# Expert rows in blocks of 128 and 64 rows on even halves of the tiles, and the second attention's normalisations moved from VectorE to ScalarE

## The chip, the core and the metric

The kernel runs on one core of a Trainium2 chip. The core has a matrix engine (TensorE, PE in the rows; PEld is its weight load), a vector engine (VectorE, DVE), an activation engine (ScalarE, ACT), a general engine that also issues indirect transfers (GpSimd, POOL) and a queue engine that issues plain transfers (SyncE, SP). The metric is the device time of one launch in microseconds (us), as a median of several runs. A profiled execution gives a trace of every instruction.

## What is computed

The input x is 64 sequences of 64 rows of 256 numbers; as rows it is 4096 x 256, kept as 32 tiles of 128 rows. Two layers follow each other, each with a gated cross attention to a context of 64 rows per sequence and a gated feed-forward part. In short:

```
x = x + tanh(g_xattn[0]) * attention0(layernorm(x), ctx, ctx)     # 32 heads of 8
x = x + tanh(g_ffn[0])   * experts(layernorm(x))                  # 64 experts of 64, top 8 of each row, and a shared expert
x = x + tanh(g_xattn[1]) * (attention1(layernorm(x), ctx, ctx) @ Wc.T + bc)   # 16 heads of 16
x = x + tanh(g_ffn[1])   * mlp_fp8(layernorm(x))                  # scaled by the largest magnitude of the whole input
```

The experts give, for each row n, the sum over its 8 best experts e of w[n,e] * (silu(gate_e x_n) * up_e x_n) @ down_e. The last part divides its input by the largest magnitude in the whole normalised array, so it can't start before the last row is normalised.

## The kernel before, in words

Everything is written by hand, engine by engine: each engine has its own program, and semaphores join them. There is no scheduler; the order in the code is the order on the engine.

**Stages.** First attention, tile by tile; routing, which normalises each tile, ranks its rows within their experts, and has POOL scatter each tile's rows to DRAM (`xs`), 8 indirect transfers a tile, one for each chosen expert (L767); the experts; the second attention; the fp8 part in two passes.

**Halves and groups.** The 32 tiles of x are two halves, the first 14 tiles and the last 18 (`HALF`). In each half an expert's rows lie together in `xs`, padded to blocks of 128 rows. A half of n tiles can need up to 8n + 63 blocks, rounded up to groups of four (`GT`): 44 groups in the first half (`NG`) and 52 in the second, 96 in all (`NGG`). A table `TAB`, made on VectorE and TensorE after the last tile is routed, tells for each block its expert and its first row.

**One group g.** SP fetches its four blocks (`fetch`, L593, 128 KB each) into one of two buffers `RAW`, after TensorE has turned the rows of group g - 2 out of it; TensorE turns the blocks (L1819), multiplies them with the gate and up weights of the block's expert (`gate_up`, six products of 128 columns per block, L1745), ScalarE takes silu, VectorE multiplies and splits into high and low halves (L1471, L1487, L1500, L1501), and TensorE multiplies with the down weights (`down`, L1848 and L1849). ScalarE and VectorE each copy half of the result to `YS` (L950, L1494), and SP stores 512 KB to `ys` (`store`, L599). In SP's program a group's turn is fetch(g + 3), then store(g - 1).

**What the halves are for.** SP issues the first fetch when all transfers of the first half's tiles have landed (`sent`). While the first half's groups run, POOL scatters the second half's rows; while the second half's groups run, POOL gathers the first half's results back (L744), eight transfers a tile, and VectorE adds each, weighted, to x (`combine`, L1453), spread evenly over the groups from NG + 8 on. Beside the first groups VectorE also works out the rows' own places and weights (`beside`). The second half's gathers and sums lie in the second attention, steps 1 to 25 or so.

**The second attention** is a software pipeline: at step t each engine works on tiles from t + 4 down to t - 4. VectorE takes the mean and variance of tile t + 4 before attention and of tile t - 3 after it; POOL makes 1/sqrt(variance + eps) of both (`deviations`, L663 and L665), between its gathers; at the next step VectorE waits for POOL (`rs2`) and normalises both tiles (L1010), then takes the largest magnitude of each row of the second (L1168) and the next means. ScalarE does exponentials (L814) and copies out of PSUM.

## Time and profile before

| | |
|---|---|
| median of 3 runs | 1257.56 us (1254.81 to 1261.38) |
| profiled execution, its own time | 1257.9 us |
| its span, first to last instruction | 1256.0 us |
| VectorE busy | 1048.0 us (83%) |
| TensorE busy | 899.3 us (72%) |
| GpSimd busy | 725.2 us (58%) |
| ScalarE busy | 702.9 us (56%) |
| transfers | 221.50 MB, mean 176 GB/s |
| TensorE's clock over the span | 0.865 of full |

No engine is busy throughout, and an engine's share is a mean over stages that have different limits, so the table doesn't tell what a stage waits for. Read it with the stages: the first attention ends at about 203 us, routing's scatter holds back the experts until 364 us, the first half's groups run to about 571 us, the second half's to 808 us, the second attention to 1086 us, and the fp8 part to the end.

### The profile page before, as it was taken

Reading aid. Unit: us, or ns where it says so; the run is one execution under the profiler, and the core shown is the slowest. Engines: PE = TensorE matmul, PEld = TensorE weight load, DVE = VectorE, ACT = ScalarE, POOL = GpSimd, SP = SyncE. Lnnn points to the kernel's source line nnn. Section 1 sums busy time; section 2 is a strip of 40 time slices with the busy share of each in tenths; the row PEclk is TensorE's granted clock in tenths of the full one; section 3 lists DMA queues with packets and bytes.
Section 4 is the critical chain, followed back from the end, with each engine's and each line's share of the span. In section 5 each row is a group of like instructions: output and inputs, shape, how many; then the busy total and the mean of one; then the engine's idle time right before and its main releaser. Section 6 shows DMA issues by size and latency. Waiting matters only on the chain. (4 is left out here: it accounts for less than half of the span.)

```text
span 1256.0 us, 31315 instructions
## 1 busy us (share of the span) xinstructions
PE 899.3 (72%) x9394; PEld 641.0 (51%) x9394; DVE 1048.0 (83%) x2645; ACT 702.9 (56%) x1370; POOL 725.2 (58%) x800
## 2 busy tenths in 40 slices
PE   5789984465527877788687877667787778676675
PEld 3455552343326766777576766535555556322343
DVE  6789998988818888897799999858987778598998
ACT  4689994455316565565456655435454545426763
POOL 3567764777777777745266654268887772290000
PEclk9899996555559999999899999878898999799888
DMA  5977772222249999998899999693233330000011
GB/s 132 270 239 230 225 220 69 89 97 97 101 163 303 349 318 342 341 312 278 256 299 321 318 311 310 197 180 87 79 91 91 92 95 18 1 0 1 34 50 50
DMA packets 198114, 221.50 MB, mean 176 GB/s; under 512 B 44957, under 2 KB 176862, under 8 KB 197726
## 3 DMA queue, kind: packets, MB, share of 16 engines
q1 hardware_dynamic: 173406, 152.72, 39.2%
q0 software_dynamic: 24576, 67.14, 16.7%
q8 instruction: 68, 1.11, 0.4%
q14 instruction: 64, 0.52, 0.1%
HBM read 114.66 MB, written 105.12 MB: 175 GB/s over the span
## 5 line engine op out<-in xcount | busy, mean ns | idle before, releaser
L1745 PE MATMUL bank<-arena,region 128*128 128x128 f16 x2496 | 230.1, 231 | 2.2 <-DVE arena L1471 1.8
L767 POOL DMA_INDIRECT xs<-V x176 | 177.6, 1009 | 66.5 <-issue 50.6
L1819 PE MATMUL bank<-arena 128*128 128x128 f16 x1536 | 154.5, 226 | 72.5 <-DMA arena<-xs 72.3
L1745 PEld LDWEIGHTS bank<-arena,region 128*128 (+1 forms) x2496 | 176.2, 104 | 9.1 <-issue 3.0
L1819 PEld LDWEIGHTS bank<-arena 128*128 128x128 f16 x1536 | 104.3, 101 | 81.7 <-DMA arena<-xs 81.6
L929 ACT COPY arena<-bank 128x1024 f16<-128x1024 f16 x96 | 96.8, 1008 | 75.6 <-PE bank L1819 74.7
L814 ACT ACTIVATE arena<-bank 128x512 f32<-128x512 f32 x192 | 108.2, 606 | 48.1 <-PE bank L1629 47.6
L1076 DVE TENSOR_REDUCE arena<-bank 128x8 f32<-128x512 f32 x192 | 122.6, 679 | 12.1 <-PE bank L1615 10.2
L944 ACT CAST arena<-arena 64x512 f16<-64x512 f32 x96 | 59.3, 618 | 130.7 <-DVE arena L1487 129.7
L1848 PE MATMUL bank<-region,arena 128*128 x384 | 93.4, 282 | 45.6 <-DVE arena L1501 29.6
L744 POOL DMA_INDIRECT arena<-ys,idx x88 | 88.7, 1008 | 54.1 <-DVE x L1453 27.3
L1471 DVE COPY arena<-bank 128x1024 f16<-128x1024 f16 x96 | 65.5, 682 | 61.3 <-PE bank L1819 60.8
L744 POOL DMA_INDIRECT region<-ys,idx x96 | 96.2, 1002 | 27.2 <-issue 27.1
L744 POOL DMA_INDIRECT V<-ys,idx x72 | 74.6, 1036 | 48.0 <-DVE x L1453 27.8
L1643 PE MATMUL bank<-arena 128*32 128x256 f32 (+1 forms) x768 | 72.8, 398 | 41.0 <-DVE arena L1088 39.0
L767 POOL DMA_INDIRECT xs<-arena,V x80 | 80.1, 1001 | 25.6 <-issue 21.3
L1879 PE MATMUL bank<-region 128*128 (+1 forms) x256 | 69.0, 399 | 34.1 <-ACT arena L984 19.6
L1849 PE MATMUL bank<-region,arena 128*128 x384 | 92.4, 279 | 0.0
L1629 PE MATMUL bank<-arena,KDS 32*128 32x256 f32 (+1 forms) x768 | 79.8, 431 | 0.7 <-ACT arena L836 0.4
L1848 PEld LDWEIGHTS bank<-region,arena 128*128 128x128 f16 x384 | 38.4, 100 | 66.1 <-issue 60.9
L1494 DVE COPY arena<-bank 128x512 f32<-128x512 f32 x96 | 66.4, 691 | 6.7 <-PE bank L1849 3.7
L1487 DVE TENSOR_TENSOR arena<-bank,arena 64x512 f32<-64x512 f32 x96 | 66.5, 693 | 4.1 <-ACT arena L940 0.5
(232 smaller groups left out, 2283.8 us busy)
## 6 DMA issues: line engine op xcount, KB each, us to landing
arena<-xs SPq DMA_DIRECT2D x384, 128.0 KB
ys<-arena SPq DMA_DIRECT2D x96, 512.0 KB
xs<-idx SPq DMA_DIRECT2D x52, 256.0 KB, 3.1
arena<-in_wpairs SPq DMA_DIRECT2D x32, 256.0 KB, 2.8
arena<-in_wpairs SPq DMA_DIRECT2D x64, 128.0 KB, 3.0
out<-arena SPq DMA_DIRECT2D x16, 256.0 KB, 2.2
xs<-idx SPq DMA_DIRECT2D x8, 384.0 KB, 3.6
xs<-V POOLq DMA_INDIRECT x176
```

The lines of the kernel that those rows point to most:

```text
L744: pool.indirect_dma_start(SLOTS[half_of(t)][t % NSLOT][:, k * H:(k + 1) * H], None, ys[half_of(t)], bass.IndirectOffsetOnAxis(ap=idx[:, t, ...
L767: pool.indirect_dma_start(xs[half_of(t)], bass.IndirectOffsetOnAxis(ap=at_row[:, t, n % 8:n % 8 + 1], axis=0), ROW[t % NROW], None).then_i ...
L814: act.activation(EX[4 * j + n], bank[4 + n], ACT.Exp, scale=d ** -0.5).then_inc(a["ex_ready"], 1)
L929: act.copy(XTP[g % 2][:, 0:2], tpm[0]).then_inc(R_["xt"], 1)
L1076: dve.tensor_reduce(XG[q][:, gp * 2 * gpu:(gp + 1) * 2 * gpu, :].rearrange("p g (m w) -> p g m w", w=rp)[:, :, r * n:(r + 1) * n, 2 * d:2 ...
L1629: mm = pe.matmul(bank[4 + n][:, b * 256:(b + 1) * 256], KD[q][rows, b, :], Q2[q % 2][rows, :, b * S:(b + 1) * S], start=True, stop=True)
L1643: mm = pe.matmul(bank[1][n * cg:(n + 1) * cg, b * 256:(b + 1) * 256], VD[j][:, b, n * cg:(n + 1) * cg], EX[4 * j + n][:, b * 256:(b + 1) * ...
L1745: mm = pe.matmul(o, lhs(a, w, k), rhs(a, w, k), start=(n == 0), stop=(n == 3 * KT - 1))
L1819: mm = pe.transpose(tpm[q // 2][:, q % 2, m, :], RAW[g % 2][:, q, m * P:(m + 1) * P], rcv("ident"))
L1848: pe.matmul(o, IH[j][:, q, :], wx, start=True, stop=False)
L1849: mm = pe.matmul(o, IL[j][:, q, :], wx, start=False, stop=True)
L1879: mm = pe.matmul(bank[at][:, :], WF8[:, k, f * P:(f + 1) * P], X8[:, k, bass.ds(c * CH, CH)], start=(k == 0), stop=(k == KT - 1))
```

## The change

**Blocks of two sizes.** The halves become 16 and 16 tiles. In each half 96 blocks keep 128 rows (`NPAIRED`), handed to the experts in turn until they are used up; what is left is cut into 128 blocks of 64 rows (`NSINGLE`). A group holds four blocks of 128 or eight of 64, in either case 512 rows: 24 groups of the first kind and 16 of the second per half, 40 in all, mixed about three to two by `ORDER`. So there are 80 groups where there were 96. A group of the second kind has eight transfers of 64 KB where the first has four of 128 KB, eight weight sets, and on TensorE 12 products of 64 columns per 128 rows in `gate_up` where there were 6 of 128, and four products in `down` where there were two (all 128 rows with the second expert, then the first 64 rows again with the first). The table, the rows' own places and the keys of the weights take more small VectorE operations.

**Second attention.** ScalarE normalises both tiles, as the first thing of its step; POOL makes for it a third and a fourth operation per step, minus the mean and its product with 1/sqrt; VectorE drops both normalisations and takes the row magnitudes one step later.

The diff, cut to its core:

```diff
-HALF = (14, 18)
+HALF = (16, 16)
...
+SUB = P // 2
+NPAIRED = (16 * HT - E) // 2
+NSINGLE = -(-(16 * HT + E - 1 - 2 * NPAIRED) // (2 * GT)) * 2 * GT
+TMAX = NPAIRED + NSINGLE
+NGA, NGB = NPAIRED // GT, NSINGLE // (2 * GT)
+NG = NGA + NGB
+NGG = NHALF * NG
+ORDER = sorted([(0, n) for n in range(NGA)] + [(1, n) for n in range(NGB)], key=lambda kn: (kn[1] + 0.5) / (NGA, NGB)[kn[0]])
...
-NROW = 25
+NROW = 23
...
         def group_at(g):
 
-            return int(g >= NG), (g - NG if g >= NG else g) * GT
+            kind, n = ORDER[g % NG]
+            return g // NG, kind, NPAIRED * kind + GT * (1 + kind) * n, GT * (1 + kind)
+
+        def group_rows(g):
+
+            kind, n = ORDER[g % NG]
+            return (NGA * kind + n) * GT * P
+
+        def fetched(g):
+
+            return 16 * sum(group_at(i)[3] for i in range(g % 4, g + 1, 4))
...
             def fetch(g):
                 v = rows(g)
+                h, kind, a, n = group_at(g)
                 for q in range(GT):
                     if g >= 2 and q % 2 == 0:
                         sp.wait_ge(R_["tp"], NT + 2 * (g - 2) + q // 2 + 1)
-                    sp.dma_start(RAW[g % 2][:, q, :], xs[group_at(g)[0]][bass.ds(v[q], P), :]).then_inc(d_xr[g % 4], 16)
+                    if kind == 0:
+                        sp.dma_start(RAW[g % 2][:, q, :], xs[h][bass.ds(v[q], P), :]).then_inc(d_xr[g % 4], 16)
+                    else:
+                        for s in range(2):
+                            sp.dma_start(RAW[g % 2][s * SUB:(s + 1) * SUB, q, :], xs[h][bass.ds(v[2 * q + s], SUB), :]).then_inc(d_xr[g % 4], 16)
 
             def store(g):
                 sp.wait_ge(M["ye"], g + 1)
                 sp.wait_ge(M["ya"], g + 1)
...
+                if inside(t + 2):
+                    pool.wait_ge(LNA["out"], STAT_BASE[2] + t + 3)
+                if inside(t - 5):
+                    pool.wait_ge(LND["out"], t - 4)
+                pool.tensor_tensor(away[:, at, :], mv[:, at, 0:1], minus[:, :].unsqueeze(1).to_broadcast([P, k, 1]), ALU.mult).then_inc(ve2, 1)
+                pool.wait_ge(ve2, 3 * n - 2)
+                pool.tensor_tensor(rs[:, at, :], ve[:, at, :], neghalf[:, :].unsqueeze(1).to_broadcast([P, k, 1]), ALU.pow).then_inc(ve2, 1)
+                pool.wait_ge(ve2, 3 * n)
+                pool.tensor_tensor(away[:, at, :], away[:, at, :], rs[:, at, :], ALU.mult).then_inc(rs2, 1)
...
+                def normed(dst, src, n, l):
+                    act.activation(dst, src, ACT.Identity, bias=away[:, n, :], scale=rs[:, n, :]).then_inc(l["out"], 1)
...
+                    if layer == 1 and t + 4 >= 1 and inside(t + 3):
+                        act.wait_ge(rs2, t + 4)
+                        normed(XG[(q + 3) % NXG].rearrange("p g (n w) -> p g n w", n=npair)[:, :, :, 0:2 * d].rearrange("p g n (k d) -> p g n k d", d=d),
+                               tile_x(t + 3).rearrange("p (n k g d) -> p g n k d", n=npair, g=G, d=d), 1 - j, LNA)
+                    if layer == 1 and inside(t - 4):
+                        act.wait_ge(rs2, t + 4)
+                        if past(t, 6):
+                            act.wait_ge(F["tp_ready"], t - 5)
+                            act.wait_ge(F["am_done"], t - 5)
+                        normed(XD[j], tile_x(t - 4), 2 + j, LND)
...
+                def largest_of(t, j):
+                    dve.wait_ge(LND["out"], t + 1)
+                    dve.tensor_reduce(AM[:, bass.ds(t, 1)], XD[j], AX.X, ALU.max, apply_absolute_value=True).then_inc(F["am_done"], 1)
...
-                    if t + 4 >= 1 and (inside(t + 3) or inside(t - 4)):
-                        dve.wait_ge(rs2, t + 4)
-                    if inside(t - 4):
-
-                        if past(t, 6):
-                            dve.wait_ge(F["tp_ready"], t - 5)
-                        norm(t - 4, 2 + j, 3, XD[j], tile_x(t - 4))
-                    if inside(t + 3):
-                        query(t + 3, 1 - j, (q + 3) % NXG)
-                    if inside(t - 4):
-                        dve.wait_ge(LND["out"], t - 3)
-                        dve.tensor_reduce(AM[:, bass.ds(t - 4, 1)], XD[j], AX.X, ALU.max, apply_absolute_value=True).then_inc(F["am_done"], 1)
+                    if inside(t - 5):
+                        largest_of(t - 5, 1 - j)
                     sums_within(t, 4)
+                    if t + 3 >= 1 and (inside(t + 4) or inside(t - 3)):
+                        dve.wait_ge(rs2, t + 3)
                     if inside(t - 3):
...
-                own = P1[:, FROM[h]:FROM[h + 1], :]
-                dve.scalar_tensor_tensor(own, OFF[:, h:h + 1, :].to_broadcast([P, HALF[h], E]), float(P), own, ALU.mult, ALU.add).then_inc(M["ix"], 1)
+                for n in range(2):
+                    own, k = P1[:, FROM[h] + 8 * n:FROM[h] + 8 * n + 8, :], 8 * h + 4 * n
+                    if k:
+                        dve.wait_ge(M["ix"], k)
+                    dve.scalar_tensor_tensor(own, OFF[:, h:h + 1, :].to_broadcast([P, 8, E]), float(P), own, ALU.mult, ALU.add).then_inc(M["ix"], 1)
+                    dve.wait_ge(M["ix"], k + 1)
+                    dve.scalar_tensor_tensor(LATER, TEND[:, h:h + 1, :].to_broadcast([P, 8, E]), float(P), own, ALU.mult, ALU.is_lt).then_inc(M["ix"], 1)
+                    dve.wait_ge(M["ix"], k + 2)
+                    dve.tensor_tensor(LATER, LATER, DELTA[:, h:h + 1, :].to_broadcast([P, 8, E]), ALU.mult).then_inc(M["ix"], 1)
+                    dve.wait_ge(M["ix"], k + 3)
+                    dve.scalar_tensor_tensor(own, LATER, float(P), own, ALU.mult, ALU.add).then_inc(M["ix"], 1)
...
+                dve.scalar_tensor_tensor(EB, P1[:, t:t + 2, :], float(NPAIRED * P), EB, ALU.is_gt, ALU.add).then_inc(M["key"], 1)
...
-                wx = RW[:, bass.ds(v[q], 1), :].rearrange("p a w -> p (a w)")
-                split(gub[j][:, q * P:(q + 1) * P], lambda a, w, k: wx[:, w * SW + k * P:w * SW + (k + 1) * P],
-                      lambda a, w, k: XTP[j][:, q, a * KT + k, :]).then_inc(M["gu"], 1)
+                parts = len(v) // GT
+                for s in range(parts):
+                    part = slice(s * P // parts, (s + 1) * P // parts)
+                    wx = RW[:, bass.ds(v[parts * q + s], 1), :].rearrange("p a w -> p (a w)")
+                    mm = split(gub[j][:, q * P + part.start:q * P + part.stop], lambda a, w, k: wx[:, w * SW + k * P:w * SW + (k + 1) * P],
+                               lambda a, w, k: XTP[j][:, q, a * KT + k, part])
...
-                    wx = RW[:, bass.ds(v[q], 1), KT * P:SW].rearrange("p a w -> p (a w)")
-                    o = yb[j][q // 2][:, q % 2, :]
-                    pe.matmul(o, IH[j][:, q, :], wx, start=True, stop=False)
-                    mm = pe.matmul(o, IL[j][:, q, :], wx, start=False, stop=True)
+                    parts = len(v) // GT
+                    wx = [RW[:, bass.ds(v[parts * q + s], 1), KT * P:SW].rearrange("p a w -> p (a w)") for s in range(parts)]
+                    for s in reversed(range(parts)):
+                        part = slice(0, (s + 1) * P // parts)
+                        o = yb[j][q // 2][part, q % 2, :]
+                        pe.matmul(o, IH[j][:, q, part], wx[s], start=True, stop=False)
+                        mm = pe.matmul(o, IL[j][:, q, part], wx[s], start=False, stop=True)
```

SP's program in the first half, between two stores (the names are the transfer's target and source, then partitions x elements). Before, a group is:

```order
L599 DMA ys<-arena 128x4x256
L584 TENSOR_LOAD arena
L593 ISA
L593 DMA arena<-xs 128x512
L593 ISA
L593 DMA arena<-xs 128x512
L593 ISA
L593 DMA arena<-xs 128x512
L593 ISA
L593 DMA arena<-xs 128x512
L599 DMA ys<-arena 128x4x256
```

After, the start of a group of 64-row blocks is below; the last two rows come eight times in all before the next store.

```order
L622 DMA ys<-arena 128x4x256
L602 TENSOR_LOAD arena
L616 ISA
L616 DMA arena<-xs 64x512
L616 ISA
L616 DMA arena<-xs 64x512
```

Eight transfers now stand where four stood, in two groups of five.

POOL's program in the second attention, one step between the gathers (`region` is the slot of a gather). Before:

```order
L744 DMA region<-ys,idx 128x256
L663 TENSOR_TENSOR ve<-mv,epsilon 128x2
L665 TENSOR_TENSOR rs<-ve,neghalf 128x2
L744 DMA region<-ys,idx 128x256
L744 DMA region<-ys,idx 128x256
```

After:

```order
L774 DMA region<-ys,idx 128x256
L686 TENSOR_TENSOR ve<-mv,epsilon 128x2
L691 TENSOR_TENSOR away<-mv,minus 128x2
L693 TENSOR_TENSOR rs<-ve,neghalf 128x2
L695 TENSOR_TENSOR away<-away,rs 128x2
L774 DMA region<-ys,idx 128x256
```

Two operations are added, both in front of the release of `rs2`.

ScalarE's program in the second attention, one step. Before it began with an exponential; after, with the two normalisations:

```order
L847 ACTIVATE arena<-x,away,rs 128x8x32
L847 ACTIVATE arena<-x,away,rs 128x256
L844 ACTIVATE arena<-bank 128x512
L869 CAST arena<-bank 128x512
L844 ACTIVATE arena<-bank 128x512
L875 COPY arena<-bank 128x512
```

The first exponential (L844) now stands behind the wait for POOL.

## Rows read from the trace of the kernel before

**Rows 1.** Busy time of each engine by stretch, clock and transfers, whole stages.

```profile
core 0: us, PE busy (x) PEld busy (x) DVE busy (x) ACT busy (x) POOL busy (x), PEclk, DMA share, GB/s
...
364.00:571.00 207.00, 162.49 (x2185) 144.13 (x2186) 171.40 (x407) 120.13 (x179) 143.86 (x143) 0.95 0.96 321
571.00:808.00 237.00, 180.47 (x2424) 159.04 (x2423) 207.94 (x388) 135.52 (x205) 119.97 (x123) 0.96 0.90 288
...
912.00:1052.00 140.00, 110.50 (x946) 76.25 (x944) 114.99 (x327) 71.17 (x162) 104.35 (x122) 0.93 0.30 86
```

**Rows 2.** POOL in order of time, the last scatters of the first half.

```profile
359.45 0.96 POOL L767 DMA_INDIRECT xs<-arena,V  x1 [0.30 <-issue]
360.72 0.96 POOL L767 DMA_INDIRECT xs<-arena,V  x1 [0.30 <-issue]
```

**Rows 3.** SP in order of time, the first fetches of the experts' rows.

```profile
364.16 15.11 SPq L593 DMA_DIRECT2D arena<-xs  x20
```

**Rows 4.** VectorE in order of time, its first operation after the table.

```profile
370.29 0.69 DVE L1471 COPY arena<-bank 128x1024 f16<-128x1024 f16 x1 [23.41 <-PE bank L1819]
```

**Rows 5.** One VectorE line, once a group: first half's window, then second's.

```profile
L1487 DVE TENSOR_TENSOR arena<-bank,arena x44: 692/693/694, 376.4 to 566.2; 64x512 f32<-64x512 f32 x44
...
L1487 DVE TENSOR_TENSOR arena<-bank,arena x52: 692/693/694, 570.6 to 803.8; 64x512 f32<-64x512 f32 x52
```

**Rows 6.** Transfers from 400 to 550 us: packets, MB, share of 16 engines' time.

```profile
q1 hardware_dynamic: 37041, 35.19, 72.2%
q0 software_dynamic: 5487, 14.97, 26.2%
```

**Rows 7.** TensorE in order of time during routing, at half clock.

```profile
301.01 0.52 PE L1745 MATMUL bank<-arena 128*128 128x65 f16 x6 [0.68 <-ACT arena L881]
301.33 0.83 PE L1745 MATMUL bank<-arena,region 128*128 128x128 f16 x6
```

**Rows 8.** TensorE in order of time within one group of the experts.

```profile
399.55 0.50 PE L1745 MATMUL bank<-arena,region 128*128 128x128 f16 x6
399.89 0.39 PE L1819 MATMUL bank<-arena 128*128 128x128 f16 x4
...
400.98 0.28 PE L1848 MATMUL bank<-region,arena 128*128 x1
401.10 0.27 PE L1849 MATMUL bank<-region,arena 128*128 x1
```

**Rows 9.** SP in order of time, two groups of the experts.

```profile
383.45 2.07 SPq L593 DMA_DIRECT2D arena<-xs  x4
...
395.60 0.43 SPq L599 DMA_DIRECT2D ys<-arena  x1
396.59 2.73 SPq L593 DMA_DIRECT2D arena<-xs  x4
```

**Rows 10.** VectorE's sums in the second half's groups, by line.

```profile
L1453 DVE SCALAR_TENSOR_TENSOR x<-V,arena,x 128x256 f32<-128x256 f32 x72 | 34.3, 477 | 1.0
```

**Rows 11.** Who waited for whom, second half's groups: total us, times, longest.

```profile
PE bank L1819 <- DMA arena<-xs: 24.3, 22, 5.4
...
PE bank L1848 <- DVE arena L1501: 22.9, 31, 2.9
```

**Rows 12.** POOL by line from 912 to 1029 us, in the second attention.

```profile
L744 POOL DMA_INDIRECT region<-ys,idx x48 | 48.2, 1004 | 13.6 <-issue 13.5
L744 POOL DMA_INDIRECT arena<-ys,idx x30 | 30.3, 1010 | 8.4 <-issue 8.1 <-DVE x L1453 0.3
L665 POOL TENSOR_TENSOR rs<-ve,neghalf 128x2 f32<-128x2 f32 x15 | 11.4, 761 | 1.2
L663 POOL TENSOR_TENSOR ve<-mv,epsilon 128x2 f32<-128x2 f32 x15 | 3.9, 258 | 0.3
```

**Rows 13.** The chain that ended last, from 852 to 1052 us, by line.

```profile
by line: POOL region L744 34.8%; issue 23.0%; POOL arena L744 13.5%; POOL rs L665 9.2%; DVE x L1453 4.4%; POOL ve L663 3.8%; DVE st L995 1.8%; DVE arena L1076 1.8%; DVE arena L1010 1.6%; DMA region<-ys,idx 1.5%; DVE mv L998 0.9%; DVE AM L11
```

**Rows 14.** VectorE's normalisations in the second attention, 808 to 1086 us.

```profile
L1010 DVE TENSOR_SCALAR arena<-x,mv,rs 128x256 f32<-128x256 f32 x63 | 23.7, 409 | 18.0 <-POOL rs L665 18.0
```

More of the change, by code:

```diff
@@ L589, in fetch @@
                 v = rows(g)
+                h, kind, a, n = group_at(g)
                 for q in range(GT):
@@ L858, in step @@
                         weight_magnitudes(t - 4)
-                sweep(act, step, LAST[layer], 12 if layer else 4)
+                if layer == 0:
+                    sweep(act, step, LAST[layer])
+                else:
+                    for t in range(-3, LAST[layer] + 1):
+                        step(t, t % NKD)
             attention(0, A[0])
@@ L1307, in _ @@
             dve.wait_ge(R_["table"], NHALF)
+            dve.tensor_reduce(npr[0:E], GTC[0:E].rearrange("p h (n two) -> p h n two", two=2)[:, :, :, 1], AX.X, ALU.add).then_inc(R_["table"], 1)
             dve.tensor_reduce(ntw[0:E], GTC[0:E], AX.X, ALU.add).then_inc(R_["table"], 1)
             dve.wait_ge(R_["table"], NHALF + 1)
-            dve.tensor_copy(ntf[0:E], ntw[0:E]).then_inc(R_["table"], 1)
-            dve.tensor_scalar(ntf128[0:E], ntw[0:E], float(P), None, ALU.mult).then_inc(R_["table"], 1)
@@ L1319, in _ @@
[L1319 to L1321 removed]
+            dve.tensor_scalar(offc[0:E], offc[0:E], float(NPAIRED), None, ALU.min).then_inc(R_["table"], 1)
+            dve.wait_ge(R_["table"], NHALF + 7)
+            dve.tensor_tensor(take[0:E], endc[0:E], offc[0:E], ALU.subtract).then_inc(R_["table"], 1)
+            dve.wait_ge(R_["table"], NHALF + 8)
@@ new lines, in _ @@
+            dve.scalar_tensor_tensor(rest[0:E], take[0:E], -2.0, ntw[0:E], ALU.mult, ALU.add).then_inc(R_["table"], 1)
+            dve.tensor_copy(takef[0:E], take[0:E]).then_inc(R_["table"], 1)
+            dve.wait_ge(R_["table"], NHALF + 9)
+            dve.tensor_copy(restf[0:E], rest[0:E]).then_inc(R_["table"], 1)
+            dve.tensor_scalar(half_rest[0:E], rest[0:E], 0.5, None, ALU.mult).then_inc(R_["table"], 1)
+            for h in range(NHALF):
+                dve.tensor_scalar(AT[0:E, h, 0:NPAIRED], tcv("tix")[0:E, 0:NPAIRED], endc[0:E, h:h + 1], None, ALU.is_ge).then_inc(R_["table"], 1)
+                dve.tensor_scalar(AB[0:E, h, 0:NPAIRED], tcv("tix")[0:E, 0:NPAIRED], offc[0:E, h:h + 1], None, ALU.is_ge).then_inc(R_["table"], 1)
@@ new lines, in _ @@
+            dve.tensor_scalar(takef128[0:E], take[0:E], float(P), None, ALU.mult).then_inc(R_["table"], 1)
+            dve.tensor_scalar(restf64[0:E], rest[0:E], float(SUB), None, ALU.mult).then_inc(R_["table"], 1)
+            dve.scalar_tensor_tensor(padb[0:E], take[0:E], -float(P), padf[0:E], ALU.mult, ALU.add).then_inc(R_["table"], 1)
+            dve.wait_ge(R_["est"], 2)
+            dve.tensor_copy(gend[0:E], bank[4][0:E, NHALF:2 * NHALF]).then_inc(R_["table"], 1)
+            dve.tensor_tensor(gstart[0:E], bank[4][0:E, NHALF:2 * NHALF], rest[0:E], ALU.subtract).then_inc(R_["table"], 1)
@@ L1325, in _ @@
+            dve.wait_ge(R_["table"], 5 * NHALF + 17)
             dve.tensor_tensor(OH[0:E], AB[0:E], AT[0:E], ALU.subtract).then_inc(R_["table"], 1)
-            dve.wait_ge(R_["est"], 3)
+            sums = lambda n: bank[5][:, n * NHALF * E:(n + 1) * NHALF * E].rearrange("p (h e) -> p h e", h=NHALF)
+            dve.tensor_tensor(OFF, sums(0), rcv("base").unsqueeze(1).to_broadcast([P, NHALF, E]), ALU.subtract).then_inc(R_["table"], 1)
+            dve.tensor_copy(TEND, sums(1)).then_inc(R_["table"], 1)
@@ L1327, in _ @@
+            dve.wait_ge(R_["table"], 5 * NHALF + 20)
+            dve.scalar_tensor_tensor(DELTA, sums(2), float(NPAIRED), TEND, ALU.add, ALU.subtract).then_inc(R_["table"], 1)
+            dve.wait_ge(R_["est"], 4)
             for h in range(NHALF):
@@ L1396, in shares @@
             def shares(n):
-                step = 2 ** 23 + 2 ** 22
+                step = (2 ** 23 + 2 ** 22) / E
                 if n == 0:
@@ L1798, in _ @@
             for h in range(NHALF):
-                o = bank[7][0:1, h * TMAX:(h + 1) * TMAX]
-                pe.matmul(o, ntf128[0:E, h:h + 1], AT[0:E, h, :], start=True, stop=False)
-                mm = pe.matmul(o, padf[0:E, h:h + 1], OH[0:E, h, :], start=False, stop=True)
+                for at, step, own in ((slice(0, NPAIRED), takef128, padf), (slice(NPAIRED, TMAX), restf64, padb)):
+                    o = bank[7][0:1, h * TMAX + at.start:h * TMAX + at.stop]
+                    pe.matmul(o, step[0:E, h:h + 1], AT[0:E, h, at], start=True, stop=False)
+                    mm = pe.matmul(o, own[0:E, h:h + 1], OH[0:E, h, at], start=False, stop=True)
             mm.then_inc(R_["est"], 1)
```

154 lines of the change are left out of this document (80 added, 74 removed).

## The prediction

> **What bounds the kernel now.** I read the table of stretches first [rows 1]. From 364 to 571 us, the first half's groups, the transfer engines are 0.96 busy and no compute engine is over 0.83 (VectorE, 171.4 of 207): this stage runs at the pace of its transfers. From 571 to 808 us, the second half's groups, transfers are still at 0.90, but VectorE is now at 207.9 of 237, because it also sums the first half's results. The waits agree: TensorE waited about as long for rows to land (24.3 us) as for VectorE's split into high and low (22.9 us, 31 times) [rows 11]. From 912 to 1052 us no engine is full in that table, VectorE at 115 of 140 and POOL at 104; there the chain decides, and the chain from 852 to 1052 us is POOL's gathers with their issue, and its two small operations: 34.8 + 23.0 + 13.5 + 9.2 + 3.8 = 84% [rows 13]. VectorE's normalisations wait 18.0 us for those small operations [rows 14]. Between routing and the groups there is a gap: VectorE ends its last operation for the table at 346.9 us and idles 23.4 us, until the first rows are there and turned, at 370.3 [rows 4]. SP's first fetch is at 364.2 us [rows 3], just behind the first half's last scatter, the 112th of POOL's scatters, which began at 360.7 us [rows 2].
>
> **Start of the groups: +20.3 us.** SP waits for the scatters of the first half, now 16 tiles and not 14: 16 scatters more. Two that follow each other begin at 359.45 and 360.72, 1.27 us apart [rows 2], so 16 x 1.27 = 20.3. Nothing covers it; all engines but POOL idle. The table itself gets 19 more small operations and one more round to TensorE. At no more than the 0.69 us of a 512-column operation [rows 5] that is 13 us at most. It lies in a gap of 17.3 us (346.9 to 364.2) that grows to 37, so it costs nothing; without the cover it would cost those 13.
>
> **First half's groups: -8 us.** Before, 44 groups from 376.4 to 570.6 (the second window's first): 194.2 us, 4.41 each [rows 5]. Now there are 40. What can hold a group:
>
> Transfers. In 150 us the plain queue moved 35.19 MB in 72.2% of the time, 3.08 us per MB, the indirect one 14.97 MB in 26.2%, 2.63 us per MB [rows 6]. A group moves 1.05 MB (four fetches of 131 KB, a store of 524 KB), 3.23 us; a scatter 0.131 MB, 0.345 us. Bytes per group don't change, and 128 scatters of the second half now lie beside 40 groups: 40 x 3.23 + 128 x 0.345 = 173 us, 4.34 each. That is the floor.
>
> TensorE. Six products of 128 columns, start to start of the block behind them, take 0.34 us, 56 ns each, and a product of the down part 0.11 to 0.12 us [rows 8]. A group of 128-row blocks is 24 + 16 turns at 56 ns and 8 at 0.11: 3.1 us. A group of 64-row blocks has 48 products of 64 columns, 16 turns and 16 down products. The price of 64 columns at full clock isn't in the trace. During routing six products of 65 columns with weights of their own take 0.32 us, 54 ns, at half clock, where 128 columns take twice that [rows 7]: there the columns set the pace, not the weights. So 27 ns if columns still set it at full clock, 54 if something fixed does: 1.3 or 2.6 us, and 4.0 or 5.3 us for the group. I take the middle, 4.6. The Trainium skill (TensorE: Matmul & The Clock Gate, Wait — 56ns, not 53.3ns?) puts the floor of short matmuls at about 25 ns, and by that rule the group would take 4.0 us; no run here shows it.
>
> SP. Four fetches took 2.07 us when nothing held them and 2.73 with waits; from the store before them to the first fetch is 0.99 us [rows 9]. So a group is 3.1 us of SP at the least, and with four fetches more, their issue priced by count and not by bytes, 5.2 us.
>
> Three light groups to two heavy ones average 3.9 us on TensorE, SP or VectorE, below 4.34, but only two row buffers lie between SP and TensorE, so a heavy group's 5.2 or 5.3 isn't spread fully. Between 4.34 (all spread) and (3 x 4.41 + 2 x 5.3)/5 = 4.77 (nothing spread) I take 4.55, for 182 us, and 4 us for the rows' own places in groups 0 and 1 (16 operations of 512 columns like the 0.69 us of L1487 [rows 5] where there were two, partly beside other work). 186 against 194.2. The bounds are 173 and 40 x 4.77 + 4 = 195.
>
> **Second half's groups: -24 us.** 52 groups in 237 us [rows 1]. VectorE was busy 207.9, of which 112 sums at 0.477 us [rows 10] are 53.4; the other 154.5 are 2.97 us a group. Now 40 x 2.97 + 128 x 0.477 = 180 us. With the old idle time of 29 us that is 209. The sums now fall four to a group on 32 groups, 2.97 + 1.91 = 4.9 us of VectorE; POOL gathers four a group at about 1.29 us [rows 12], 5.2 us; transfers need 3.23 + 4 x 0.345 = 4.6. Three engines near 5 us leave less room for the heavy groups, so I add 4: 213. Bounds: 190, if VectorE's idle mostly goes, and 229, if each of the 16 heavy groups takes 1 us more than that.
>
> **Second attention: -6 us.** Of the second half's gathers 16 go: each is 100.5/78 = 1.29 us of POOL with its issue [rows 12], -20.6. POOL gets two operations more per step, like L663, 0.26 us and 0.02 before it: 0.56 on some 25 steps that have gathers, +14. Sum -6.6. VectorE loses 63 normalisations of 0.41 us [rows 14] and 16 sums, some 33 us, but it isn't the chain there, so this is worth nothing but slack. ScalarE gains 64 operations, at VectorE's 0.41 us each 26 us; at 71 of 140 us [rows 1] it has room. What waits longer is queued behind them: exponentials and the copy for the next maxima, and TensorE and VectorE behind those. The maxima that hang on that copy are VectorE's of the next step but one after the means that POOL waited for, so a whole step of about 8 us (117 us for 15 [rows 12]) covers it. If that cover were gone the two operations' 0.8 us would show in each of 25 steps, +20. Bounds: -20 and +14.
>
> First attention, routing's own pace, and the fp8 part keep their work: 0.
>
> **Sum.** +20.3 - 8 - 24 - 6 = -18 (rounded), from the profiled execution's own 1257.9 us (span 1256.0 and 1.9 around it): 1240 us. The median of the runs, 1257.56, is 0.3 below that execution, so 1240 stands for the median too.
>
> **Rivals.**
> (a) The heavy groups cost more and the kernel gets slower. Place: the 32 groups of 64-row blocks, at SP's eight fetches and TensorE's doubled products. If they take 6.3 us and not about 5.3, and the light ones can't go below 4.5, that is 32 x 1.0 = 32 us: 1272. For it: two buffers only, and the store stands in SP's queue behind the fetches. Against it: SP and TensorE each have slack in the other three groups. It decides from 18/32 = 0.55 us per heavy group on. Chance 0.13.
> (b) Transfers to 64 partitions run at half the rate. Then a heavy group's 0.52 MB of fetches takes 3.2 and not 1.6 us of transfer time: first half 173 + 16 x 1.6 = 199, second about 10 us more, with the waits of the late rows some 5: 1240 + 13 + 10 + 5 = 1268. The Trainium skill (SBUF — State Buffer, Door 1: The DMA port swizzle) says so: 64 neighbouring partitions reach only half of the ports. No row here prices such a transfer by itself; two that follow each other go to both halves of the partitions, and stores lie between. Chance 0.10.
> (c) Heavy groups are cheap (27 ns per product, SP hidden): 176 and 203 us in the two halves, and POOL's added operations lie partly in its issue gaps, -10: 1257.9 + 20.3 - 18 - 34 - 10 = 1216. Chance 0.18.
> (d) The second attention gains nothing: POOL's chain gets longer by its two operations and by locked moments beside VectorE, or ScalarE becomes part of it. +10 there where I took -6: 1256, no change. Chance 0.13.
> The forecast itself, 1226 to 1254, has 0.46.
>
> **Range and chances.** 1212 to 1274 leaves out the far ends of (a) and (c), about 2 in 10. A measurement here tells 0.5%, 6.3 us, from no change. Faster than 1251: all of (c) and most of the forecast, 0.62. Within: the forecast's upper end and (d), 0.15. Slower: (a) and (b), 0.23.
>
> **What would show it.** First fetch at about 384 us, not 364; 80 instances of the silu product, 40 of them over about 186 us from the first on, then 213; from 400 us on the transfers' share still at 0.95 or more in the first half (if it drops to 0.85 and TensorE or SP waits, (a) is right; if the share stays at 1.0 with fewer GB/s, (b)); in the second attention POOL still the chain, steps of about 7.8 us where they were 8.3, ScalarE busy some 26 us more and VectorE 30 less. The prediction is wrong if the groups' pace differs by over 0.4 us from 4.55 and 5.3, or if VectorE's steps there now end on ScalarE.

## The result and the profile after

The changed kernel is slower: 1291.84 us median of 10 runs (1288.06 to 1303.53) against 1262.24 of 10 for the kernel before beside it, ratio 1.0243 [1.0205, 1.0281]. The forecast was 1240. The profiled execution took 1295.67 us, its span is 1293.8.

Set side by side by the events that bound each stage (first fetch; the once-a-group silu product; the fp8 part's first magnitude), the profiled executions differ so, in us:

| stage | before | after | change | forecast |
|---|---|---|---|---|
| start to first fetch | 364.2 | 384.4 | +20.2 | +20.3 |
| first fetch to first silu product | 12.2 | 14.7 | +2.5 | 0 |
| first half's groups | 194.2 | 224.5 | +30.3 | -8 |
| second half's groups, first to last product | 233.2 | 224.6 | -8.6 | -24 |
| last product to fp8 part | 285.4 | 275.5 | -9.9 | -6 |
| fp8 part | 166.8 | 170.0 | +3.2 | 0 |

So the groups carry the miss: 449 us where 399 (186 and 213) were forecast. The fp8 part wasn't changed; its profile took 166.8 us where TensorE's mean granted clock over the last 168 us was 0.87 or 0.88 (before, eight_small) and 170 us where it was 0.80 to 0.84 (the changed kernel, attn_only, both_light), so its 3.2 us go with the clock of the execution and not with the change. The rows of the silu product give the two halves their bounds (40 each, as forecast); a group now takes 5.61 and 5.76 us, where [rows 5] gave 4.41 and 4.57. Both differ by over 0.4 us from the 4.55 and 5.3 that the prediction set as its test.

```profile
L1564 DVE TENSOR_TENSOR arena<-bank,arena x40: 692/693/694, 399.1 to 617.3; 64x512 f32<-64x512 f32 x40
L1564 DVE TENSOR_TENSOR arena<-bank,arena x40: 692/693/694, 623.6 to 848.2; 64x512 f32<-64x512 f32 x40
```

The table of stretches answers to [rows 1] (columns as there). In the first half the transfers fell from 0.96 to 0.78 busy and from 321 to 250 GB/s, and VectorE from 171 of 207 us to 169 of 240. Nothing in it is full any more: the sign that the prediction had written down for its rival (a), provided that TensorE or SyncE waits.

```profile
384.00:624.00 240.00, 197.91 (x2502) 151.32 (x2503) 169.06 (x401) 111.52 (x163) 126.57 (x127) 0.93 0.78 250
624.00:850.00 226.00, 190.23 (x2356) 142.06 (x2356) 178.43 (x354) 105.40 (x156) 130.80 (x139) 0.95 0.82 255
```

SyncE in order of time over a 128-row group, a 64-row group, and one more of each. It goes from fetches to store to fetches; what lies between a store and the next fetch is its load of the table's entries, not a wait.

```profile
499.70 2.94 SPq L613 DMA_DIRECT2D arena<-xs  x4
503.06 0.38 SPq L622 DMA_DIRECT2D ys<-arena  x1
504.30 5.67 SPq L616 DMA_DIRECT2D arena<-xs  x8
510.07 0.54 SPq L622 DMA_DIRECT2D ys<-arena  x1
511.55 2.42 SPq L613 DMA_DIRECT2D arena<-xs  x4
514.08 0.41 SPq L622 DMA_DIRECT2D ys<-arena  x1
```

TensorE in the same stretch; the answer to [rows 8]. A 64-row group's block of 12 products and four turns (a turn is the transposing of the next group's rows) starts at 503.55, the next at 504.69 (1.1 us; a 128-row block behind it goes from 507.30 to 507.86). Its down products come in pairs 0.32 to 0.34 us apart, two pairs a block.

```profile
503.55 1.09 PE L1822 MATMUL bank<-arena,region 128*128 128x64 f16 x12
504.47 0.39 PE L1903 MATMUL bank<-arena 128*128 128x128 f16 x4
504.69 1.00 PE L1822 MATMUL bank<-arena,region 128*128 128x64 f16 x12
505.53 0.39 PE L1903 MATMUL bank<-arena 128*128 128x128 f16 x4
...
507.30 0.50 PE L1822 MATMUL bank<-arena,region 128*128 128x128 f16 x6
507.63 0.39 PE L1903 MATMUL bank<-arena 128*128 128x128 f16 x4
507.86 0.58 PE L1822 MATMUL bank<-arena,region 128*128 128x128 f16 x6
...
510.45 0.30 PE L1939 MATMUL bank<-region,arena 128*64 x1
510.59 0.27 PE L1940 MATMUL bank<-region,arena 128*64 x1
510.79 0.28 PE L1939 MATMUL bank<-region,arena 128*128 x1
510.91 0.27 PE L1940 MATMUL bank<-region,arena 128*128 x1
511.11 0.30 PE L1939 MATMUL bank<-region,arena 128*64 x1
```

Averaged over all groups (TensorE's time from the start of one group's gate and up products to the start of the next's; gate and up with turns + wait before down + down + last step; the down part behind a group's gate and up is that of the group before, and each part is averaged by kind), a 128-row group holds TensorE 2.91 + 0.72 + 0.81 + 0.11 = 4.55 us and a 64-row group 4.19 + 0.46 + 2.59 + 0.20 = 7.44. The prediction had 4.6, and 5.3 at most.

Why 1.1 us a block, when the products themselves can follow each other at 28 to 30 ns? One line's instructions from 440 to 600 us tell: beside the products and their weight loads TensorE's own sequencer has 663 address operations, one for every weight whose place depends on the expert: four in a block of 128 rows, eight in a block of two experts. Where nothing else holds it they start 124 ns apart: eight of them from 503.93 to 504.80 us (the second view) are seven steps in 0.87 us. One takes 46 ns; the trace doesn't tell what fills the rest. 8 x 0.124 = 0.99 us.

```profile
L1822 PE MATMUL bank<-arena,region x992: 192/203/261, 440.8 to 600.0; 128*128 128x64 f16 x114, 128*128 128x128 f16 x85
L1822 PEldq FUSED_REGOPS  x663: 46/46/46, 440.5 to 599.9; - x166
```

```profile
L1822 PEldq FUSED_REGOPS  x8: 46/46/46, 503.9 to 504.8; - x8
```

Theory P, then: TensorE holds the groups, through the 64-row groups' address operations (sharp form) or doubled products (blunt form). Theory S: SyncE does, through the issue of eight fetches. Theory N: transfers to 64 partitions are slow, the prediction's rival (b).

### The profile page after: what moved, and what is told of

It is laid out like the page before. It is cut to its first block, busy times and chain, and to the rows that moved or that the text cites. A ratio compares the mean times of both kernels' runs of the same rounds, so it can differ in the third digit from the quotient of the medians.

```text
span 1293.8 us, 32071 instructions
## 1 busy us (share of the span) xinstructions
PE 943.6 (73%) x9659; PEld 628.6 (49%) x9659; DVE 998.5 (77%) x2549; ACT 688.4 (53%) x1370; POOL 724.1 (56%) x879
## 4 chain that ended last, share of the span: by engine, by line
DVE 23%; issue 16%; POOL 15%; PE 15%; SPq 13%; DMA 12%; ACT 7%; DVEq 0%; POOLq 0%; ACTq 0%
SPq L616 6%; POOL region L774 4%; DMA arena<-in_wpairs 4%; DVE arena L1645 3%; DMA arena<-xs 3%; PE bank L1822 3%; PE bank L1939 3%; POOL arena L774 2%; DVE HM L1613 2%; ACT arena L844 2%; DVE arena L1643 2%; POOL V L774 2%; POOL xs L797 2%; SPq L613 2%; PE bank L1903 2%
## 5 line engine op out<-in xcount | busy, mean ns | idle before, releaser
L1822 PE MATMUL bank<-arena,region 128*128 128x64 f16 (+1 forms) x2880 | 240.0, 218 | 3.8 <-DVE arena L1548 2.8
L797 POOL DMA_INDIRECT xs<-V x192 | 192.0, 1000 | 71.0 <-issue 55.5
L1822 PEld LDWEIGHTS bank<-arena,region 128*128 (+1 forms) x2880 | 186.8, 103 | 26.3 <-issue 12.4
L1903 PE MATMUL bank<-arena 128*128 128x128 f16 x1280 | 130.0, 228 | 77.9 <-DMA arena<-xs 77.6
L1939 PE MATMUL bank<-region,arena 128*128 x448 | 123.5, 292 | 35.5 <-issue 20.9
L976 ACT COPY arena<-bank 128x1024 f16<-128x1024 f16 x80 | 80.8, 1010 | 114.7 <-PE bank L1903 109.7
L1903 PEld LDWEIGHTS bank<-arena 128*128 128x128 f16 x1280 | 85.4, 102 | 82.5 <-DMA arena<-xs 82.4
L1940 PE MATMUL bank<-region,arena 128*128 x448 | 119.3, 283 | 0.0
L844 ACT ACTIVATE arena<-bank 128x512 f32<-128x512 f32 x192 | 107.7, 602 | 11.2 <-PE bank L1706 11.1
L1571 DVE COPY arena<-bank 128x512 f32<-128x512 f32 x80 | 55.3, 692 | 36.6 <-PE bank L1940 34.9
L1720 PE MATMUL bank<-arena 128*32 128x256 f32 (+1 forms) x768 | 72.0, 397 | 11.7 <-DVE arena L1135 10.1
L797 POOL DMA_INDIRECT xs<-arena,V x64 | 62.9, 982 | 19.5 <-issue 17.7
L1758 PE MATMUL bank<-cst,arena 128*128 128x128 f32 x256 | 44.9, 302 | 35.6 <-ACT arena L869 31.7
```

Source lines behind the costliest of these rows:

```text
L797: pool.indirect_dma_start(xs[half_of(t)], bass.IndirectOffsetOnAxis(ap=at_row[:, t, n % 8:n % 8 + 1], axis=0), ROW[t % NROW], None).then_i ...
L844: act.activation(EX[4 * j + n], bank[4 + n], ACT.Exp, scale=d ** -0.5).then_inc(a["ex_ready"], 1)
L976: act.copy(XTP[g % 2][:, 0:2], tpm[0]).then_inc(R_["xt"], 1)
L1822: mm = pe.matmul(o, lhs(a, w, k), rhs(a, w, k), start=(n == 0), stop=(n == 3 * KT - 1))
L1903: mm = pe.transpose(tpm[q // 2][:, q % 2, m, :], RAW[g % 2][:, q, m * P:(m + 1) * P], rcv("ident"))
L1939: pe.matmul(o, IH[j][:, q, part], wx[s], start=True, stop=False)
```

## The experiments

All ratios are to the kernel before, run beside each; by the same measure the changed kernel is 1.0243.

**fetch4: SyncE relieved, TensorE not.** 64-row groups fetch four whole blocks of the other kind.

```diff
-                    if kind == 0:
-                        sp.dma_start(RAW[g % 2][:, q, :], xs[h][bass.ds(v[q], P), :]).then_inc(d_xr[g % 4], 16)
-                    else:
-                        for s in range(2):
-                            sp.dma_start(RAW[g % 2][s * SUB:(s + 1) * SUB, q, :], xs[h][bass.ds(v[2 * q + s], SUB), :]).then_inc(d_xr[g % 4], 16)
+                    if True:
+                        sp.dma_start(RAW[g % 2][:, q, :], xs[h][bass.ds(v[q * (1 + kind)], P), :]).then_inc(d_xr[g % 4], 16)
...
```

> This run leaves out the right rows: each 64-row group (32 of 80) fetches four whole blocks of 128 rows in place of eight half blocks, and works on them as before; bytes, TensorE's products and their order are those of the changed kernel (median 1291.8 us; 449 us from the first to the last silu product). Theory P (TensorE): a 64-row group takes 7.4 us because TensorE's sequencer computes 40 weight addresses for it at 0.124 us each and its down products come at 0.61 us a block, so fewer fetches help little: 1265 to 1290 us. Theory S (SyncE's issue): eight fetches at 0.65 us and more make SyncE late, so a 64-row group falls to what a 128-row group takes, 4.6 us: 32 x 2.8 = 90 us less, about 1200 us. Theory N (transfers to 64 partitions are slow): the same, about 1200 us.

Measured: 1265.15 us, 1.0003 [0.9976, 1.0030]. That is just inside P's range and far from the 1200 of S and N. SyncE now waits, three times as long as in the changed kernel (waits of SyncE from 384 to 850 us, first of the changed kernel, then of this one; L620 stands before the store and waits for the results' copy):

```profile
SPq L620 <- ACT arena L997: 47.8, 22, 5.7
```

```profile
SPq L620 <- ACT arena L997: 138.8, 74, 5.9
```

A 64-row group still holds TensorE 7.36 us, a 128-row group 3.99: (3 x 3.99 + 2 x 7.36)/5 = 5.34, and the halves went at 5.25 and 5.38. These two must agree, since TensorE's waits are counted in; what tells that TensorE is the bound here is that rows hardly hold it any more. Its waits for rows from 400 to 800 us, first of the changed kernel, then of this one:

```profile
PE bank L1903 <- DMA arena<-xs: 30.2, 22, 3.9
```

```profile
PE bank L1903 <- DMA arena<-xs: 3.3, 2, 2.9
```

**pe_light: TensorE relieved, SyncE not.**

```diff
-                parts = len(v) // GT
+                parts, v = 1, v[::len(v) // GT]
```

(in gate_up and in down alike.)

> This run leaves out half of the experts' weights: in each 64-row group TensorE uses the first expert's weights for all 128 rows of a block, so it has the 24 gate and up products, 8 down products and 20 address computations of a 128-row group; the eight fetches stay. Theory P: the 64-row group falls from 7.4 us towards 4.6, at most 90 us less: 1200 to 1230 us. Theories S and N: SyncE's eight fetches or their transfers still set the pace, so within 15 us of the changed kernel, 1277 to 1300 us.

Measured: 1277.25 us, 1.0101 [1.0066, 1.0136]: at the edge of what S and N expected, 14.6 us below the changed kernel. TensorE now waits for rows, 84.3 us from 400 to 800 us:

```profile
PE bank L1903 <- DMA arena<-xs: 84.3, 50, 5.5
```

SyncE's timeline, store to store, is 3.76 us for a 128-row group (454.81 to 458.57), 7.68 for the 64-row one behind it, then 3.72 and 3.99:

```profile
454.81 0.53 SPq L622 DMA_DIRECT2D ys<-arena  x1
455.86 2.60 SPq L613 DMA_DIRECT2D arena<-xs  x4
458.57 0.42 SPq L622 DMA_DIRECT2D ys<-arena  x1
460.04 6.11 SPq L616 DMA_DIRECT2D arena<-xs  x8
466.25 0.53 SPq L622 DMA_DIRECT2D ys<-arena  x1
467.29 2.59 SPq L613 DMA_DIRECT2D arena<-xs  x4
469.97 0.38 SPq L622 DMA_DIRECT2D ys<-arena  x1
471.25 2.59 SPq L613 DMA_DIRECT2D arena<-xs  x4
473.96 0.40 SPq L622 DMA_DIRECT2D ys<-arena  x1
```

Over all cycles of this run in which SyncE doesn't wait before the store, the means are 3.85 us (31 of 128-row groups) and 7.19 (30 of 64-row groups; the 7.68 above is a long one): (3 x 3.85 + 2 x 7.19)/5 = 5.19, and the halves went at 5.43 and 5.48. So SyncE sets most of the pace here; it waits for the results' copy 43.3 of the 466 us.

**both_light: both relieved.** The two edits together.

> This run leaves out the right rows and half of the weights: 64-row groups fetch four whole blocks and TensorE does for them what it does for a 128-row group, so that 80 groups of one kind are left, with the changed kernel's start, tables and second attention. All theories: 80 groups at 4.45 us = 356 us in place of 449, about 1200 us. If the groups stay above 5 us here, none of the three is the cause, and the start of the groups (own places, scatters) or the stores have to be looked at.

Measured: 1231.34 us, 0.9722 [0.9662, 0.9781]. The groups take 4.74 and 5.12 us, with the transfers' share back at 0.92 (405 to 590 us; 0.81 in the changed kernel). So 5.2 per cent of the time is the price of the 64-row groups, and all of it goes only when both engines are relieved: SyncE alone gives back 2.4, TensorE alone 1.4. My 1200 was too low: it used 4.45 us for all 80 groups; the first half has the own places, and the second the gathers.

**fixed_rows and fetch4_fixed: address operations or products?** All 64 products stay, the weights' places are fixed.

```diff
-                    wx = RW[:, bass.ds(v[parts * q + s], 1), :].rearrange("p a w -> p (a w)")
+                    at = bass.ds(v[q], 1) if parts == 1 else slice(parts * q + s, parts * q + s + 1)
+                    wx = RW[:, at, :].rearrange("p a w -> p (a w)")
```

(down alike). First with the eight fetches:

> This run leaves out the choice of expert in the 64-row groups: their products take fixed weights, so all 48 gate and up products and 16 down products stay as they are, and only the 40 address computations of each such group go. Theory P in its sharp form (it is the address computations, not the products): the gate and up stage of a 64-row group falls from 4.05 us towards the 2.2 us of a 128-row group, 32 x 1.5 to 1.9 = 48 to 60 us less, 1232 to 1245 us. Theory P in its blunt form (it is the doubled products): within 15 us of the changed kernel. Theories S and N: the same as the changed kernel within 10 us.

Measured: 1282.34 us, 1.0135 [1.0072, 1.0199]: 9.5 us below the changed kernel, which is inside what the blunt form and S and N expected, and far from the sharp form's. Taken alone it would speak against the address operations. The trace says why it doesn't. The gate and up part of a 64-row group fell from 4.19 to 3.20 us, but that of a 128-row group rose from 2.91 to 3.73, and TensorE's waits for rows from 400 to 800 us rose from 30.2 to 62.8: SyncE took the gain. So it was run again with four fetches:

> This run leaves out the right rows and the choice of expert in the 64-row groups: they fetch four whole blocks (as fetch4, 1265 us), and their doubled products take fixed weights, so TensorE has all 64 products of such a group and none of its 40 address computations. If the computations are TensorE's price (sharp form): near both_light, 1231 to 1240 us. If the doubled products are (blunt form): near fetch4, 1255 to 1267 us. The down products, which came at 0.61 us a block with and without computations, should keep it from reaching both_light entirely: 1240 to 1250 is what I expect.

Measured: 1240.58 us, 0.9810 [0.9767, 0.9854], in the range that I gave. From fetch4's 1.0003 the address operations alone take 1.9 per cent; the doubled products take the other 0.9 down to both_light, or a little more, since both_light has 20 address operations in such a group and this run none. A 64-row group's block now starts 0.58 us before the next, and the 12 products themselves take 0.36:

```profile
464.55 0.52 PE L1822 MATMUL bank<-arena,region 128*128 128x64 f16 x12
464.91 0.39 PE L1903 MATMUL bank<-arena 128*128 128x128 f16 x4
465.13 0.51 PE L1822 MATMUL bank<-arena,region 128*128 128x64 f16 x12
465.48 0.39 PE L1903 MATMUL bank<-arena 128*128 128x128 f16 x4
```

Its down part stays at 2.65 us, so that is not a matter of addresses.

**pe_light_act: half of the fetches issued by ScalarE.** On pe_light, rows 64 to 127 of each block.

```diff
-                        for s in range(2):
+                        for s in range(2 if g < 3 else 1):
...
+                act.wait_ge(R_["tp"], NT + 2 * (g - 2) + half + 1)
+                for q in (2 * half, 2 * half + 1):
+                    act.dma_start(RAW[g % 2][SUB:P, q, :], xs[h][bass.ds(starts[g][2 * q + 1], SUB), :]).then_inc(d_xr[g % 4], 16)
...
```

> This run leaves out half of the experts' weights as pe_light does (1277 us), and of the eight fetches of a 64-row group from the fourth group on, ScalarE's queue issues four (rows 64 to 127 of each block); SyncE is left with four. Transfers, bytes and partitions are those of pe_light. Theory S (SyncE's issue): near both_light, 1231 to 1245 us. Theory N (narrow transfers are slow, whoever issues them): stays at 1270 to 1280 us. ScalarE's own time, four issues of about 0.7 us and eight registers in a group, may give some of it back.

Measured: 1251.37 us, 0.9885 [0.9840, 0.9929]. Between the two: the same transfers from two queues give back 2.2 of the 3.8 per cent. S, but not S alone, or ScalarE's own time.

**eight_small.** Four whole blocks, and four transfers of 64 bytes each beside them.

```diff
...
+                    if kind:
+                        sp.dma_start(scrap[g * GT + q:g * GT + q + 1, :], xs[h][bass.ds(v[2 * q + 1], 1), 0:32]).then_inc(d_xr[g % 4], 16)
...
```

> This run leaves out what both_light leaves out (1231 us, right rows and half of the weights of the 64-row groups), and SyncE issues four more transfers in each such group, of 64 bytes each, to a place that nothing reads; TensorE waits for all eight. Bytes are those of both_light, the count of issues that of pe_light (1277 us). Theory S (it is the count of issues on SyncE): 1260 to 1280 us if a small transfer takes SyncE the 0.65 us of a large one. Theory N (it is the half blocks' transfers themselves): 1231 to 1240 us.

Measured: 1421.93 us, 1.125 [1.1189, 1.1311], outside both. The test failed as a test: TensorE waited for the small transfers themselves, so it says nothing of the count of issues.

```profile
PE bank L1906 <- DMA scrap<-xs: 71.8, 9, 10.1
```

**eight_wide.** In its place: eight fetches to all 128 partitions, half the columns each.

```diff
...
+                    for s in range(1 + kind):
+                        part = slice(s * XW // (1 + kind), (s + 1) * XW // (1 + kind))
+                        sp.dma_start(RAW[g % 2][:, q, part], xs[h][bass.ds(v[q * (1 + kind)], P), part]).then_inc(d_xr[g % 4], 16)
...
```

> This run leaves out what both_light leaves out (ratio 0.972: right rows and half of the weights of the 64-row groups), but each of the four whole blocks of such a group is fetched in two transfers of 128 partitions and half the columns: eight issues of 64 KB, as in pe_light (ratio 1.010), with no transfer to 64 partitions. SyncE took at least 0.468 us to issue a transfer to 64 partitions and 0.332 for one to 128. If the price is the count alone: near pe_light, 1.004 to 1.012 (1268 to 1278 us). If it is the 64-partition form, in issue or transfer: near both_light, 0.972 to 0.982 (1228 to 1240 us). With the issue at 0.33 + 0.19 us each I expect between: 4.2 us of SyncE where pe_light has 5.3, ratio 0.985 to 0.995. Packets are half as long here, which could cost transfers something of its own.

Measured: 1256.68 us, 0.9915 [0.9886, 0.9944], in my range. The count, with its halved packets, takes half of SyncE's price (1.9 per cent above both_light), the 64-partition form the other half. Where in the transfer that half lies is told by two views. The issue: SyncE needs 468 ns at the least for one to 64 partitions, 332 for one to 128 (issues from 440 to 610 us, the changed kernel):

```profile
L616 SPq DMA_DIRECT2D arena<-xs x96: 468/469/1482, 449.6 to 601.4; - x96
...
L613 SPq DMA_DIRECT2D arena<-xs x78: 332/355/1798, 439.9 to 608.9; - x78
```

That is 0.136 us more for each, and 8 x 32 x 0.136 = 35 us in all, so the issue alone can make up the 1.9 per cent (24 us).

The moving: from 400 to 600 us the plain queue took 200 us x 16 engines x 0.592 / 36.82 = 51.5 us of engine time per MB in pe_light, and 50.7 in both_light, which has no 64-partition transfers (packets, MB, share of 16 engines' time). In eight_wide it is 200 x 16 x 0.640 / 39.40 = 52.0: its shorter packets cost 2.5 per cent.

```profile
q1 hardware_dynamic: 39739, 36.82, 59.2%
```

```profile
q1 hardware_dynamic: 45856, 43.55, 69.0%
```

```profile
q1 hardware_dynamic: 50202, 39.40, 64.0%
```

So N falls as it was priced: if packets to 64 partitions took twice as long, those fetches, about a fifth of the bytes, would have raised the time per MB by a fifth. It is 2 per cent. Whether one such transfer lands later without taking more of the engines' time isn't shown.

**The other parts of the change.** The second attention alone, on the experts before:

> The kernel before with the change's second attention alone (normalisations on ScalarE, magnitudes a step later, two more operations a step on GpSimd); experts in 128-row blocks, halves of 14 and 18. If the 9.9 us that the stretch from the last silu product to the fp8 stage lost in the changed kernel come from this part: ratio 0.990 to 0.995, 1252 to 1258 us. If they come from the second half's fewer gathers (128 in place of 144): within 0.3 per cent of before.

Measured: 1271.05 us, 1.0052 [1.0022, 1.0082]: a small loss, neither expectation. ScalarE's first instruction of a step now waits for GpSimd's fourth, 35.7 us from 912 to 1052, and GpSimd has that step between its gathers. That this wait makes the loss isn't shown: in the same 140 us ScalarE's waits sum to 61.6 us here and to 68.9 in the kernel before, there mostly for TensorE.

```profile
ACT arena L827 <- POOL away L675: 35.7, 17, 3.9
```

Even halves alone (128-row blocks, 48 and 48 groups):

```diff
-HALF = (14, 18)
+HALF = (16, 16)
...
```

> The kernel before with even halves alone: 16 and 16 tiles, blocks of 128 rows, 48 and 48 groups, second attention as before. The groups start 20 us later (16 more scatters). First half 48 groups at 4.2 to 4.4 us = 202 to 211 us (+8 to +17), second half 47 at 4.7 to 4.9 = 221 to 230 (-3 to -12), second attention 5 to 10 us shorter for its 16 gathers fewer or unchanged: ratio 1.010 to 1.020, 1275 to 1290 us. If even halves by themselves were free, the ratio would be within 0.5 per cent of 1.

Measured: 1268.09 us, 1.0018 [0.9994, 1.0042]: no change, which the second case had and the sum did not.

The changed kernel with the old second attention:

> The changed kernel with the second attention of the kernel before; experts, tables and even halves as changed. The new attention alone took 1.0052 of before's time, so without it the changed kernel should be 3 to 7 us faster: 1285 to 1289 us, ratio 1.018 to 1.022. If the new attention gains with even halves (its GpSimd step has fewer gathers beside it), it is slower than the changed kernel instead: 1295 to 1300 us.

Measured: 1283.06 us, 1.0171 [1.0100, 1.0243], just below what was expected without the new step, and on its side of the changed kernel. The stretch from the last product to the fp8 part is 270.9 us there: 14.5 less than before by even halves, and 4.6 less than with the new step. These are single profiled executions. By them even halves give back in the second attention most of the 20 us that they cost at the start.

**act_half: the changed kernel, whole, with ScalarE's four fetches.**

> The changed kernel, whole, with four of the eight fetches of each 64-row group (rows 64 to 127 of the blocks, from the fourth group on) issued by ScalarE's queue. With SyncE's issue relieved and TensorE's 7.4 us unrelieved it should come near fetch4 (1265 us), less what ScalarE gives back: 1268 to 1280 us, ratio 1.004 to 1.013, faster than the changed kernel and not than the one before. If TensorE alone set the pace, no change from 1292.

Measured: 1281.27 us, 1.0142 [1.0085, 1.0198]: about 1 per cent better than the changed kernel, short of what I expected; TensorE's 7 us per 64-row group stay. No kernel here that does the whole computation beats the one before.

## Why the prediction was wrong, point by point

- **Start, +20.3:** right, +20.2; the table's own operations cost nothing there.
- **First half's groups, -8 (now +30.3), and second, -24 (now -8.6):** the step that failed is the size of the 64-row group, in both. The prediction let three light groups and two heavy ones "average 3.9 us on TensorE, SP or VectorE, below 4.34", so that transfers stayed the bound and the two row buffers added 0.2. On SyncE a light group is 3.85 us and a heavy one 7.19 (not 3.1 and 5.2), 5.19 on average (pe_light); on TensorE, its short waits counted in, 4.0 and 7.4 (not 3.1 and 4.6), 5.34 (fetch4). Both stand above the transfers, and together they gave 5.61 and 5.76: relieving one alone left 5.25 or more, relieving both 4.74 and 5.12.
- **Inside TensorE's term** the price of 64 columns at full clock, the point where 27 and 54 ns were weighed, came out at 28 to 30 ns. The Trainium skill (TensorE: Matmul & The Clock Gate, Wait — 56ns, not 53.3ns?) has about 25 ns as the floor of short products; the trace's 28 to 30 lie 3 to 5 ns above it. What was left out is the address operation ahead of each weight whose place depends on the expert: [rows 8] show products alone, and there the 124 ns hide: a block's six products and four turns of 56 ns are 140 ns per address. With 12 products of 29 ns, four turns and eight addresses it is 72, and they no longer hide. The down part was doubled, to 16 products, and cost 2.43 us (the median) to 2.6 (the mean), three times the 0.77 to 0.8 before and not the 1.8 that 16 x 0.11 gives.
- **Inside SyncE's term** the price of a fetch was too low. The sum's 5.2 is 0.99 from the store to the first fetch and eight fetches at 2.07/4 = 0.52. A fetch to 64 partitions takes 0.65 us at an even pace, and in pe_light one issue in eight lasts 0.7 us or more, so that the eight take 5.9 us on average; from the store to the first of them it is 1.2.
- **Own places, 4 us:** 16 operations, eight in a block ahead of VectorE's next copy, 401.58 to 407.37. The first two groups took 9.0 and 8.8 us where the kernel before took 4.24 and 4.35, and 8.8 and 9.0 in both_light, whose other 38 groups of that half take 4.5 on average. So this term was nearer 9 than 4.
- **Without the heavy groups:** both_light's halves took 189.8 and 199.5 us (186 and 213 forecast), and its median 1231 stands 9 below the forecast. That bears out the price of the other terms taken together, not the forecast, which had heavy groups in it.
- **Second attention, -6:** -9.9, and its two terms had the right signs: -14.5 by exp_only for the 16 gathers (-20.6 forecast), +3.3 (attn_only) to +4.6 for the new step (+14). Each was priced too high, by 6 and by 9 to 11 us; that the sum came within 4 us is luck.
- **Rivals:** (a) was right in place and kind, at SyncE's fetches and TensorE's products, and heavy groups took about 2 us more than the 5.2 or 5.3 that it starts from, where 0.55 was to decide. The prediction gave it 0.13, on the ground that both engines have slack in the other groups; that slack is what was computed wrongly. (b) is refuted as it was priced, by the transfer engines' time. The Trainium skill (SBUF — State Buffer, Door 1: The DMA port swizzle) has 64 neighbouring partitions reach only half of the ports. The trace doesn't show that in the engines' time: 51.5 against 50.7 us per MB. No run here times one such transfer by itself. (c) had the price of a 64-column product nearly right, 27 ns, but the halves didn't take its 176 and 203 us; (d) didn't come, since the second attention gained.

What stays open: why a down product behind one with another count of output rows starts 0.2 us later where 0.11 is usual, and how much of pe_light_act's remaining 1.6 per cent is ScalarE's own time and how much the 64-partition issue.

## What to carry to other kernels

Price a finer cut by the engine that issues it, not by the work that it saves: here the same bytes and columns in twice as many pieces doubled the fetches on one queue and the address computations on another, and 16 groups fewer of 96 didn't pay for that. A sequencer's time is invisible while products hide it; when products are halved, count the instructions with a run-time address and find their spacing in the trace first. And when two engines are late in the same place, relieve both in one run, since either alone shows a part only.

## What the runs showed of the hardware that was not expected

A product whose weights' place is computed at run time costs TensorE's sequencer 124 ns per place, over four times the 28 to 30 ns of a 64-column product. The issue of a plain transfer with half as many partitions took longer, not shorter: 468 against 332 ns. And a transfer of 64 bytes from DRAM to DRAM held TensorE for up to 10.1 us. The plain queue then took 160 x 16 x 0.692 / 22.90 = 77 us per MB from 440 to 600 us where both_light has 50.7, which over the 36 of them that were issued is an estimated 17 us of engine time each:

```profile
q1 hardware_dynamic: 25223, 22.90, 69.2%
```
